# Softmax of a head pair: ScalarE's four biased exponentials with row sums against a VectorE subtraction, one exponential and a VectorE sum

**Trace summary.** How to read it: one execution, slowest core, us unless ns; L and a number is a source line. 1 busy time by engine, 2 the same in 40 slices (tenths; PEclk the granted TensorE clock), 3 DMA queues, 4 the chain that set the end, 5 groups by cost and what they waited for, 6 DMA issues and landing times.

```text
span 218.3 us, 3779 instructions; the slowest of 8 cores (213.7 to 218.4 us)
## 1 busy us (share of the span) xinstructions
PE 191.9 (88%) x1362; PEld 153.0 (70%) x1362; DVE 128.4 (59%) x229; ACT 91.1 (42%) x259; POOL 103.2 (47%) x146
## 2 busy tenths in 40 slices
PE   0980399999799999989999989999999699899993
PEld 0320386879689888878988978988984346688880
DVE  1040075389896739899898999779342225622322
ACT  2041051136539734543643644553316131844440
POOL 1030005043322304573759899989868409533331
PEclk9998579899889999999999999999999999999999
DMA  3899999950019002901910933202412110000101
GB/s 105 215 285 262 268 318 326 327 224 0 0 57 359 22 3 89 342 2 26 342 68 3 291 146 92 104 0 83 162 46 59 53 29 0 3 0 6 48 3 48
DMA packets 13811, 26.27 MB, mean 120 GB/s; under 512 B 1568, under 2 KB 7712, under 8 KB 12768
## 3 DMA queue, kind: packets, MB, share of 16 engines
q1 hardware_dynamic: 13696, 25.77, 36.6%
q0 software_dynamic: 96, 0.26, 0.4%
HBM read 24.24 MB, written 0.52 MB: 113 GB/s over the span
## 4 chain that ended last, share of the span: by engine, by line
PE 61%; DVE 10%; POOL 9%; DMA 8%; issue 4%; ACT 3%; SPq 2%; POOLq 0%; DVEq 0%; ACTq 0%
PE ps L733 18%; PE ps L779 9%; PE ps L856 7%; PE ps L783 5%; PE ps L722 5%; POOL m_gu L341 5%; DMA rope_rows<-in_rope_table,pos_row 4%; PE ps L867 4%; PE ps L744 4%; DMA m_gu<-in_wqkv 4%; PE ps L711 3%; DVE by_sin L512 3%; PE ps L766 3%; DVE wo_lo L553 2%; DVE by_cos L509 2%
## 5 line engine op out<-in xcount | busy, mean ns | idle before, releaser
L341 POOL TENSOR_SCALAR m_gu<-tern,signs 128x176 f16<-128x176 f16 x64 | 35.7, 581 | 0.0
L330 POOL TENSOR_TENSOR q_rot<-by_cos,by_sin 128x512 f32<-128x512 f32 x16 | 21.6, 1351 | 23.7 <-DVE by_sin L512 22.3
L417 ACT ACTIVATE probs<-ps,neg_max 128x64 f32<-128x64 f32 x64 | 19.2, 314 | 18.8 <-DVE neg_max L548 18.8
L733 PE MATMUL ps<-xr_hi,wq_hi 128*128 128x256 f32 x128 | 23.2, 306 | 2.3 <-DVE by_sin L512 2.2
L856 PEld LDWEIGHTS ps<-c_t,m_gu 128*128 128x128 f16 x352 | 21.3, 98 | 4.9 <-issue 0.6
L335 POOL TENSOR_TENSOR probs<-probs,row_inv 128x256 f32<-128x256 f32 x16 | 9.8, 614 | 30.7 <-DVE row_inv L565 30.7
L856 PE MATMUL ps<-c_t,m_gu 128*128 128x128 f16 x352 | 22.9, 219 | 0.0
L711 PE MATMUL ps<-m_gu,c_t 128*128 128x512 f32 x32 | 17.0, 681 | 6.5 <-DMA m_gu<-in_wqkv 6.5
L512 DVE SCALAR_TENSOR_TENSOR by_sin<-ps,sin_t 64x512 f32<-64x512 f32 x32 | 22.0, 689 | 0.4
L733 PEld LDWEIGHTS ps<-xr_hi,wq_hi 128*128 128x128 f32 x128 | 18.4, 199 | 4.5 <-issue 4.4
L529 DVE TENSOR_TENSOR wq_lo<-raw,wq_hi 128x1024 fp32r<-128x1024 f32 x16 | 21.3, 1331 | 0.4 <-ACT wq_hi L439 0.3
(11 more groups left out here) (103 smaller groups left out, 345.0 us busy)
## 6 DMA issues: line engine op xcount, KB each, us to landing
raw<-in_wqkv SPq DMA_DIRECT2D x7, 1280.0 KB, 10.6
wo<-in_wo SPq DMA_DIRECT2D x8, 1024.0 KB, 6.8
m_gu<-in_wqkv SPq DMA_DIRECT2D x8, 256.0 KB, 8.7
raw<-in_wqkv SPq DMA_DIRECT2D x1, 1024.0 KB, 10.2
h_hi<-in_w_gu SPq DMA_DIRECT2D x1, 704.0 KB, 17.6
h_lo<-in_w_gu SPq DMA_DIRECT2D x1, 704.0 KB, 19.2
raw<-tern_d SPq DMA_DIRECT2D x32, 22.0 KB, 1.9
c_t<-in_ctx_t SPq DMA_DIRECT2D x4, 128.0 KB, 5.8
```

What stands on the lines that cost most here:

```text
L330: pool.tensor_tensor(q_rot[n % Q_BUFS][:, :, :, :].rearrange("p b h q -> p h b q"), by_sequence(by_cos[n % 2][:, :, :]), by_sequence(by_si ...
L341: pool.tensor_scalar(m_gu[:, w, kt, :, k, :], tern[w][:, (2 * kt) ^ k, :, :], signs[:, kt * OCT + k:kt * OCT + k + 1], 1.0, ALU.mult, ALU. ...
L417: ins = act.activation(probs[n % 2][:, b, :], s_bank(n)[:, b * SEQ:(b + 1) * SEQ], ACT.Exp, bias=neg_max[:, n % 2, b:b + 1], accum_out=row ...
L733: ins = pe.matmul(q_ps[:, j, :], a[:, k, c], b[:, k, :], start=(s == 0), stop=(s == len(steps) - 1))
```

**Timings so far.**

- time, median of 3 runs: 221.15 us (220.93 to 222.13)
- time of the profiled execution: 220.21 us
- its span (slowest core, number 1): 218.4 us (cores 213.7 to 218.4)
- TensorE matmul busy: 191.9 us, 88%
- VectorE busy: 128.4 us, 59%
- ScalarE busy: 91.1 us, 42%
- GpSimd busy: 103.2 us, 47%
- chain that ended last: TensorE 61%, VectorE 10%, GpSimd 9%, DMA 8%, issue 4%, ScalarE 3%

**Task.**

```python
def _L0_xattn_ref(query, key, value, position_ids, src_mask, Wq, Wk, Wv, Wo):
    B, S, E = (2, 256, 512)
    H, KVH, D = (32, 8, 128)
    ...
    q = q * cos + _rotate_half(q) * sin
    k = k * cos + _rotate_half(k) * sin
    k = jnp.repeat(k, GROUPS, axis=1)
    v = jnp.repeat(v, GROUPS, axis=1)
    scores = jnp.einsum('bhqd,bhkd->bhqk', q, k) / jnp.sqrt(jnp.float32(D))
    mask = src_mask[:, None]
    scores = jnp.where(mask == 0, jnp.float32(-1000000000.0), scores)
    attn = jax.nn.softmax(scores, axis=-1)
    x = jnp.einsum('bhqk,bhkd->bhqd', attn, v)
    x = x.transpose(0, 2, 1, 3).reshape(nb, q_len, H * D)
    return x @ Wo
...
x = x + _L0_xattn_ref(_layernorm(x, axis=-1), ctx_4096, ctx_4096, pos_BxS2, mask_BxSxS2_ik0, L0_xattn_Wq, L0_xattn_Wk, L0_xattn_Wv, L0_xattn_Wo)
x = x + _L0_ffn_ref(_layernorm(x, axis=-1), L0_ffn_w_gate, L0_ffn_w_up, L0_ffn_w_down)
```

**Modification.** For each pair, ScalarE's four exponentials of 128x64, which read the scores in PSUM, take the negated maximum as bias and accumulate the row sums, become one exponential of 128x256 in place in SBUF. VectorE computes the maximum without negation, then subtracts it from the scores (PSUM) into the probabilities' buffer, and later sums the rows of the exponentials ahead of the reciprocal. The PSUM bank of the scores is free after the subtraction instead of after the exponentials.

```diff
-        neg_max = sb("neg_max", [P, 2, CORE_BATCHES], F32)
+        row_top = sb("row_top", [P, 2, CORE_BATCHES], F32)
...
+        shifted, summed = sem("shifted"), sem("summed")
...
             def exponentials(n):
-                at_least(act, t_done, n - 1)
-                act.wait_ge(max_ready, n + 1)
-                for b in range(CORE_BATCHES):
-                    ins = act.activation(probs[n % 2][:, b, :], s_bank(n)[:, b * SEQ:(b + 1) * SEQ], ACT.Exp,
-                                         bias=neg_max[:, n % 2, b:b + 1], accum_out=row_sum[:, n % 2, b:b + 1])
-                ins.then_inc(exp_done, 1)
+                act.wait_ge(shifted, n + 1)
+                act.activation(probs[n % 2][:, :, :], probs[n % 2][:, :, :], ACT.Exp).then_inc(exp_done, 1)
...
             def row_max(n):
-                at_least(dve, exp_done, n - 1)
+                at_least(dve, shifted, n - 1)
                 dve.wait_ge(filled, n + 1)
-                dve.tensor_reduce(neg_max[:, n % 2, :], scores_3d(n), AX.X, ALU.max, negate=True).then_inc(max_ready, 1)
+                dve.tensor_reduce(row_top[:, n % 2, :], scores_3d(n), AX.X, ALU.max).then_inc(max_ready, 1)
+
+                at_least(dve, t_done, n - 1)
+                dve.wait_ge(max_ready, n + 1)
+                dve.tensor_tensor(probs[n % 2][:, :, :], scores_3d(n),
+                                  row_top[:, n % 2, :].unsqueeze(2).to_broadcast([P, CORE_BATCHES, SEQ]),
+                                  ALU.subtract).then_inc(shifted, 1)
...
                 dve.wait_ge(exp_done, n + 1)
+                dve.tensor_reduce(row_sum[:, n % 2, :], probs[n % 2][:, :, :], AX.X, ALU.add).then_inc(summed, 1)
+                dve.wait_ge(summed, n + 1)
                 dve.reciprocal(row_inv[:, n % 2, :], row_sum[:, n % 2, :]).then_inc(inv_ready, 1)
...
                 if n < LAST:
-                    at_least(pe, exp_done, n)
+                    at_least(pe, shifted, n)
```

**After the run.** The edit cost 1.9% of the run time.

| | before | after |
|---|---|---|
| time, median of 4 runs | 221.04 us (220.65 to 222.13) | 225.32 us (224.29 to 227.8) |
| ratio | | 1.0186, 95% interval 1.0115 to 1.0257 |
| spans of the 8 cores, profiled execution | 213.7 to 218.4 us | 218.9 to 222.4 us |
| mean of these spans | 216.5 us | 221.1 us |
| VectorE busy, slowest core | 128.4 us | 140.8 us |

A forecast was written before the change was run, and what follows sets the result against it. VectorE's program order (slots 1, 4 to 9) and TensorE's own work were taken as alternating bounds. Terms 1.1 + 2.0 + 0.5 + 1.1 + 0.2 = 4.9 us, less 0.4, gave 225.6 us, between 223.2 and 229.0.

The forecast's parts named there:

- The main cause: In slots 1 and 4 to 9 TensorE's next queries wait for VectorE's rotation, so added VectorE operations lengthen them.
- The cost of the operations: On VectorE over 128x256: subtraction some 0.6 us with its wait, sum 0.5 us, 1.1 us a slot.
- slot 9: Slot 9 pays subtraction and sum in full, 1.1 us.
- The idle time of slots 2, 3 and 11 to 13: Slots 2, 3 and from 10 on have about a microsecond of idle each, which swallows both operations.
- VectorE's wait for GpSimd's ternary step: In slots 5 to 8 a 0.75 us wait hides the subtraction; the sum costs 2.0 us; slot 4 likewise, 0.5.
- The last two slots: Softmax is a chain there: subtraction and sum add 1.1 us, shorter exponentials give back about 0.9, so 0.2.
- The 0.4 us taken off for ScalarE's earlier splits: Earlier splits on ScalarE were to take 0.4 us off the sum of 4.9 us.
- The strongest way to the other side: ScalarE's late splits hold the slots; freeing it by 0.9 us a slot gives 219.5 us; chance of faster 0.05.
- VectorE's order: Slots 1 and 4 to 9 pay 1.1 + 2.0 + 0.5 + 1.1 us, 4.7 together.

The follow-up runs named there:

- the first experiments: Four kernels, 218.61 us before: new softmax only in idle slots 218.81, only in VectorE-bound slots 226.13; changed kernel without row sum 220.41, with four accumulating exponentials 228.43 us.
- the first two traces: Profiled executions of the kernel before and of the whole change, core spans 213.7 to 218.4 us and 218.9 to 222.4 us.

**Why the prediction came out, and which of its steps did not.**

The measured time was 225.3 us against 221.0 before; the forecast was 225.6. A slot is the work on one of the 16 head pairs, from its masking on VectorE to the next one's. The main cause is the one named: the two operations stand in VectorE's program order ahead of the rotation of the queries, and TensorE's next queries wait for that rotation. Slots 1 and 4 to 9 became 4.1 us longer together for that. The proof is the place. With the new softmax only in the eight slots where VectorE waits for scores or stands outside the queries' path (0, 2, 3 and 11 to 15) the kernel took 218.8 us against 218.6 for the kernel before on that chip; with it only in slots 1 and 4 to 10 it took 226.1, of which some 3.3 us are falls of the clock beyond those of the kernel before. A second cause was not forecast: falls of TensorE's granted clock, 1.2 us by the mean of the cores.

1. The cost of the operations. The prediction put the subtraction at 0.6 us and the sum at 0.5, from neighbours over the same 128x256. The subtraction took 0.42 us and began 0.53 us after the maximum; the sum took 0.41 and pushed the reciprocal back by 0.45. Both are somewhat cheaper than forecast, so slot 1 paid 0.93 us and not 1.1, and slot 9 paid 0.85 and not 1.1. The wait of the subtraction for the maximum shows in the rows: where nothing waits for the maximum, the next operation begins 0.34 us after it (113.14 to 113.48 us in the trace before), with the wait 0.53. The Trainium skill, "VectorE: DVE Perf Modes", section "The DRAIN you can't avoid", says that a next operation that is not held starts earlier; the trace agrees, by 0.19 us.

2. The idle time of slots 2, 3 and 11 to 13 swallows both operations. It did: slots 3 and 11 to 13 kept their lengths to 0.01 us, and slot 2 did on the cores whose clock held. With the new softmax in these slots and not in the tight ones, VectorE's wait for the scores ahead of the masking of slot 4 went from 1.40 to 0.40 us, and slot 3 ahead of it stayed at 7.47 us.

3. In slots 4 to 8 VectorE's wait for GpSimd's ternary step hides the subtraction, and only the sum counts. The size was right: slots 4 to 8 grew by 2.3 us, forecast 2.5. With the subtraction alone they did not grow at all, with the sum alone by 0.47 each. The reason is the one given in slots 5 and 7, where the printed wait for GpSimd went from 0.75 to 0.23 us. In slots 6 and 8 it stayed at 0.75, and the low part of the query weights on VectorE took 1.25 us instead of 1.78; no run shows why it had been longer. What is fixed there is the way from the rotation over GpSimd's sum and comparison to the ternary step, 4.09 us before and after in slot 6. Slot 4 has no ternary step: there a wait for TensorE hid the subtraction (3.58 us before, 3.05 after), which the prediction had put down to the same reason as the others. In slot 9 the prediction had both operations paid in full, and they were, 0.85 us.

4. The last two slots. Subtraction and sum were to add 1.1 us there and the shorter exponentials to give back 0.9, +0.2 in all; slot 14 became 0.3 us shorter and the stretch from the masking of slot 15 on stayed as it was (52.2 and 52.1 us). The step was mis-sized by 0.5 us. One exponential of 418 ns in place of four of 314 ns pays where the softmax is a chain: with four accumulating exponentials put back slot 14 took 3.29 us, 0.65 more.

5. The 0.4 us taken off for ScalarE's earlier splits. This step failed. With four accumulating exponentials put back, ScalarE was busy for 87.5 us instead of 77.4 (91.1 before the change), and slots 4 to 9 took 51.22 us against 51.21: no gain at all from these 10 us of relief. The strongest way to the other side, a faster kernel through a freed ScalarE, rested on the same thought and falls with it.

6. TensorE's clock. This was missing from the sum. In slot 10 TensorE now waits 1.20 us for the probabilities, turns them in 0.44 us, and waits 0.65 us for the rotation; on six of eight cores the granted clock then fell to its lower level, 1.2 GHz, for some 3.5 us, the 24 query matmuls took 4.61 us where a core with its full clock took 3.07, and the slot took 10.2 to 10.35 us instead of 8.8. Over the eight cores that is 1.1 us in slot 10 and 0.1 in slot 2. With eight extra matmuls in the waits of each of these two slots the clock stayed at 1.00 on the four cores read, and slots 0 to 14 together were shorter by 0.8 to 2.2 us than in the changed kernel beside it, although TensorE had more to do.

So the mechanism was right, and that the total was met so closely is partly luck, as errors cancelled. The means of the cores give 4.1 us from VectorE's order (forecast 4.7), -0.3 in the last two slots (forecast +0.2), nothing from the splits (forecast -0.4), +1.2 from the clock (forecast none), and -0.4 from an earlier start of the slots and the stretch behind them, which the change does not explain. That is the 4.6 us by which the mean span grew.

What stays open: why some cores keep their clock in the same waits. Longer waits are not needed for a fall: in slot 2 of the kernel before TensorE waited 0.33 and 0.94 us on core 7, and two of eight cores had one; with the subtraction alone seven had one there and none in slot 10. Over the four kernels of the first experiments the falls were worth between nothing and 3.6 us more than in the kernel before, by the means of the cores: with the change in slots 1 and 4 to 10 only, six cores had one more behind slot 15 (53.6 to 53.9 us instead of 52.1), which neither the kernel before nor the whole change showed in its trace. So whether the whole change costs 1.9% or somewhat more depends on the chip and run, while the 4.1 us of VectorE's order, less 0.3 in slot 14, are the same on every core that was read.

**What to carry to other kernels.**

Moving work from a lightly loaded engine to another is priced slot by slot: find which engine's program order releases the next slot, and ask whether the new operation stands on the way to that release or beside a wait. Here two operations of 0.42 us differed four to one, the sum at 3.1 us (behind the wait for GpSimd, ahead of the rotation) and the subtraction at 0.75 (beside it), each measured alone. When a wait of TensorE grows, add the risk of its clock: about 1.5 us a fall in slot 10 here, where the waits themselves were 1.20 and 0.65 us, and up to 2.6 us in slot 2 of another execution (11.45 us instead of 8.8).

**What was not expected of the hardware.**

Behind two waits of 1.20 and 0.65 us, with 0.44 us of matmuls between, the granted clock of TensorE fell to half on six of eight cores, and not on the two others with the same waits. The Trainium skill, "TensorE: Matmul & The Clock Gate", section "Part 1: The HAM clock gate", has two levels, 1.2 and 2.4 GHz, and says that the monitor runs freely, so that the same kernel shows different numbers of slow matmuls from run to run. The trace agrees with the two levels: the granted clock reads 1.00 or, from 133 to 136 us on core 7, 0.50, and groups of four query matmuls take 0.64 or 1.05 us. It shows such a variation too, here between cores: the same slot takes 8.8 us on one core and 10.3 on the next. No run here shows that the monitor's running freely is the reason.

The lengths of the slots were otherwise very steady: apart from clock falls, slots 3 to 5 and 8 of one kernel agreed within 0.02 us over all cores of the first two traces, which is what made terms of 0.1 us readable where the kernel's own time scattered by 1 to 3 us.
